# First attention: denominators computed four units ahead instead of three, and the inverting exponential one logarithm later in ScalarE's order

**Trace summary.** The page is one execution under the profiler, slowest core; times in us unless marked ns, Lnnn a source line. Parts: engine busy times, 40 slices in busy tenths (PEclk is TensorE's granted clock), DMA queues, the critical chain, the costliest instruction groups (busy, mean ns, idle before and its releaser), DMA issues. The chain is left out here.

```text
span 2623.9 us, 62371 instructions
## 1 busy us (share of the span) xinstructions
PE 2454.3 (94%) x20644; PEld 1605.9 (61%) x20644; DVE 2080.9 (79%) x6697; ACT 1997.5 (76%) x3679; POOL 1797.5 (69%) x3824
## 2 busy tenths in 40 slices
PE   5999999999999999999879989999999999989998
PEld 3677767667776766776423335554555555468887
DVE  5899889889988988998664668888888888746665
ACT  4999999999999999999424447677767767657776
POOL 4778878877887887787351237777777767746555
PEclk8999999999999999999989989999999999989999
DMA  4223223323322332232100135544554454200011
GB/s 125 66 68 85 66 58 84 85 65 66 85 67 59 83 85 66 58 77 55 44 0 0 39 78 106 108 100 92 105 109 88 103 105 96 53 1 33 25 33 41
DMA packets 104000, 181.36 MB, mean 69 GB/s; under 512 B 20672, under 2 KB 90048, under 8 KB 91584
## 3 DMA queue, kind: packets, MB, share of 16 engines
q1 hardware_dynamic: 99936, 175.80, 29.6%
q10 hardware_dynamic: 3744, 1.57, 0.3%
HBM read 116.25 MB, written 60.29 MB: 67 GB/s over the span
## 5 line engine op out<-in xcount | busy, mean ns | idle before, releaser
L928 POOL TENSOR_SCALAR ratio_scores<-ratio_scores,ratio_max_cols 128x512 f32<-128x512 f32 (+3 forms) x1024 | 542.6, 538 | 159.9 <-DVE ratio_max_cols L806 159.6
L213 PE MATMUL bank<-ratio_k_stack,ratio_q_stack 102*128 102x512 bf16 (+7 forms) x2048 | 508.9, 303 | 41.2 <-DVE ratio_max_cols L806 33.8
L1510 DVE CUSTOM_DVE_ANT_0 zeroed_unused<-bank,zeroed_drop 128x512 bf16<-128x512 f32 (+3 forms) x1024 | 440.1, 485 | 107.5 <-PE bank L213 107.4
L806 DVE CUSTOM_DVE_ANT_0 ratio_scores<-bank,ratio_scores 128x512 f32<-128x512 f32 (+3 forms) x1024 | 472.5, 490 | 22.2
L1392 ACT ACTIVATE arena<-bank 128x512 f32<-128x512 f32 x640 | 369.9, 593 | 147.7 <-PE bank L1276 146.3
L796 DVE TENSOR_TENSOR ratio_scores<-bank,ratio_inverse 128x512 f32<-128x512 f32 x640 | 436.0, 681 | 15.3 <-PE bank L213 8.9
L662 ACT ACTIVATE ratio_prob<-bank 128x512 f32<-128x512 f32 x640 | 378.7, 592 | 71.1 <-PE bank L561 69.9
L651 ACT ACTIVATE ratio_inverse<-bank 128x512 f32<-128x512 f32 x640 | 382.3, 597 | 11.9 <-PE bank L216 11.8
L561 PE MATMUL bank<-const_f_sb,ratio_scores 128*128 128x128 f32 x2560 | 386.1, 273 | 1.2 <-ACT ratio_prob L662 1.0
L655 ACT ACTIVATE ratio_inverse<-ratio_inverse 128x1024 f32<-128x1024 f32 x320 | 338.9, 1059 | 10.1
L1644 POOL TENSOR_SCALAR_AFFINE_SELECT arena<-arena 128x256 f32<-128x256 f32 (+1 forms) x640 | 229.4, 364 | 162.7 <-ACT arena L1392 160.1
(11 more groups left out here) (218 smaller groups left out, 4809.1 us busy)
## 6 DMA issues: line engine op xcount, KB each, us to landing
ratio_parts_q<-arena SPq DMA_DIRECT2D x96, 128.0 KB
ratio_parts_k<-arena SPq DMA_DIRECT2D x96, 128.0 KB
zeroed_parts_q<-shared_parts SPq DMA_DIRECT2D x96, 128.0 KB
zeroed_parts_k<-shared_parts SPq DMA_DIRECT2D x96, 128.0 KB
ratio_q_stack<-ratio_parts_q SPq DMA_DIRECT2D x31, 384.0 KB
ratio_k_stack<-ratio_parts_k SPq DMA_DIRECT2D x31, 384.0 KB
zeroed_q_stack<-zeroed_parts_q SPq DMA_DIRECT2D x31, 384.0 KB, 4.7
zeroed_k_stack<-zeroed_parts_k SPq DMA_DIRECT2D x31, 384.0 KB, 7.9
```

The source lines that it names most:

```text
L213: i = e.matmul(bank[:, off:off + w], qs[0:rows, s, hh, ib * P:(ib + 1) * P], ks[0:rows, s, hh, 0:w], start=(k == 0), stop=mask is None, sk ...
L806: i = e.tensor_tensor_reduce(seg, dot_banks[n % 2][:, at], seg, 1.0, 0.0, ALU.mult, ALU.max, mx[:, pair % M_BUFS, c:c + 1])
L928: i = e.tensor_scalar(seg, seg, -1.0, mx[:, pair % M_BUFS, c:c + 1], ALU.mult, ALU.add)
L1510: i = e.tensor_tensor_reduce(unused[:, n % 2, at], bank[:, at], drop[:, L - (ib + 1) * P:L], 1.0, 0.0, ALU.add, ALU.max, mx[:, pair % FOLD ...
```

**Old kernel.**

| | kernel before |
|---|---|
| median of three runs | 2616.9 us (2615.95 to 2619.94) |
| profiled execution, own time | 2625.67 us |
| its span | 2623.9 us |
| mean granted TensorE clock | 0.984 |
| PE busy | 2454.3 us (94%) |
| DVE busy | 2080.9 us (79%) |
| ACT busy | 1997.5 us (76%) |
| POOL busy | 1797.5 us (69%) |
| first weigh to last weigh starts (L796) | 39.7 to 1252.1 us |
| 640 to 940 us: PE, DVE, ACT, POOL busy of 300 | 286.45, 269.41, 279.20, 241.53 us |

**Task.**

```python
dot = jnp.einsum('bhid,bhjd->bhij', q, k)
q_norm_sq = jnp.sum(q * q, axis=-1, keepdims=True)
k_norm_sq = jnp.sum(k * k, axis=-1, keepdims=True)
vals = q_norm_sq + k_norm_sq.transpose(0, 1, 3, 2)
scores = dot * dot / (vals - 2.0 * dot + EPSILON) * SCORE_SCALE
scores = scores + mask[None, None, :, :]
attn = jax.nn.softmax(scores, axis=-1)
out = jnp.einsum('bhij,bhjd->bhid', attn, v)
...
return out @ w_out + b_out
```

**Change tried.** DENOM_LEAD goes from 3 to 4: TensorE's denominators and ScalarE's logarithm in slot n are of unit n+4. The exponential that inverts a pair becomes a function of its own, invert, called in even slots n for the units n+2 and n+3 behind the logarithm of unit n+4; before, it stood in the same even slot behind the logarithm of unit n+3, which it reads. Before the loop there are now four logarithms and then the exponential of the first pair; before there were two logarithms, the exponential and a third logarithm. The buffers keep their numbers (six of inverses, three shared banks). The rest of the diff renames a variable, splits a condition in two, and moves VectorE's call of stats behind calls that are active only at the end of the stage, when stats is not.

```diff
-DENOM_LEAD = 3
+DENOM_LEAD = 4
...
                 q.wait_ge(s["denoms"], n + 1)
                 q.wait_ge(s["weighed"], n - INV_BUFS + 1)
                 e.activation(inv[:, n % INV_BUFS, :], shared("denoms", n)[:, :], ACT.Ln, scale=-2.0, bias=EPS_RATIO).then_inc(s["log_den"])
-                if n % 2:
-                    both = inv[:, n % INV_BUFS - 1:n % INV_BUFS + 1, :]
-                    q.wait_ge(s["log_den"], n + 1)
-                    e.activation(both, both, ACT.Exp, scale=-1.0).then_inc(s["inverse"])
+
+            def invert(n):
+
+                both = inv[:, n % INV_BUFS - 1:n % INV_BUFS + 1, :]
+                q.wait_ge(s["log_den"], n + 1)
+                e.activation(both, both, ACT.Exp, scale=-1.0).then_inc(s["inverse"])
...
             for n in range(DENOM_LEAD):
                 inverse(n)
+            for n in range(1, DENOM_LEAD - 1, 2):
+                invert(n)
             for n in range(total + 2 * HALF_UNITS):
                 half, at = divmod(n, HALF_UNITS)
                 if 0 <= n - BACK_LAG < total:
                     exponential(n - BACK_LAG)
                 if n + DENOM_LEAD < total:
                     inverse(n + DENOM_LEAD)
+                if (n + DENOM_LEAD - 1) % 2 and DENOM_LEAD - 1 <= n + DENOM_LEAD - 1 < total:
+                    invert(n + DENOM_LEAD - 1)
```

More of the change, by code:

```diff
@@ L747, in act @@
                     keep_row(b, step // 2)
-                g, at = divmod(n - BACK_LAG - KEEP_GROUP_AT, N_UNITS)
-                if 0 <= g < total // N_UNITS and at == 0:
+                g, k = divmod(n - BACK_LAG - KEEP_GROUP_AT, N_UNITS)
+                if 0 <= g < total // N_UNITS and k == 0:
                     keep_group(g)
@@ L877, in dve @@
                     weigh(n)
+                if n < total:
                     maxima(n)
@@ L883, in dve @@
                     normal(half // 2 + 1, R_XN_AT.index(at))
-                if half % 2 and at in R_STATS_AT and half // 2 + 2 < B:
-                    stats(half // 2 + 2, R_STATS_AT.index(at))
                 if n - total in EARLY_XN:
@@ L891, in dve @@
                     keep_rank_early()
+                if half % 2 and at in R_STATS_AT and half // 2 + 2 < B:
+                    stats(half // 2 + 2, R_STATS_AT.index(at))
                 g = ratio_group_at(n, total // N_UNITS)
```

**Predicted.** The prediction took VectorE, running unit after unit, to set the first attention's time except where it waits for ScalarE at a new half's preparation. Saving 12 us over 31 halves, less about 1 us at the start, gave 2606 us, range 2594 to 2616.

**Outcome.** The edit hardly moved the run time (-0.21%).

| | before | changed |
|---|---|---|
| median, first comparison (20 executions each) | 2618.49 us (2610.86 to 2622.87) | 2613.06 us (2608.58 to 2620.97) |
| ratio, 95% interval | | 0.9979 (0.9971 to 0.9987) |
| profiled execution, own time | 2625.67 us | 2609.52 us |
| its span, granted clock | 2623.9 us, 0.984 | 2607.8 us, 0.987 |
| ACT busy over the span | 1997.5 us | 1966.5 us |

The changed kernel is faster by 0.21% (0.13 to 0.29%), 5.4 us between the medians. The profiled executions lie 16.1 us apart, but that is the distance of two single executions: the one of before (2625.67 us) is slower than each of its 20 timed ones. What the trace can give is the time of one stage, and there the first attention is 11.1 us shorter.

The account below looks back on a forecast made before the run.

Parts of the forecast that it names:

- The likeliest outcome: Whole kernel: faster by over 0.2%, chance 0.68; against 0.24 for within 0.2% and 0.08 for slower by over 0.2%.
- only VectorE's waits count: First attention: 0.14 us of ScalarE's time per pair, about 45 us over 320, mostly off the path except ahead of VectorE's waits.
- The size per half: First attention, slots of q, k, norms and partly the one before q: 0.4 us saved per half, 31 halves, 12 us.
- One microsecond lost at the start: Before the first exponential: two logarithms more, 0.49 us each, run first and cost about 1 us.
- The granted clock: Whole kernel: the prediction named no clock term in its sum of 11 us less.
- the longer lead adds no wait: First attention: a sixth inverse buffer is already free and the bank rotation keeps its order, so no wait is added.
- The feared case: Projection ends last throughout; q and k slots' two-segment denominator unit costs 0.06 us more; 62 and the start cost 5 us: 2622 us.

**Why the time fell by half of what was predicted.**

What was measured: the median fell from 2618.5 to 2613.1 us (ratio 0.9979, 0.9971 to 0.9987), 5.4 us, and in a second comparison the ratio was 0.9977 (0.9966 to 0.9989). The prediction was 11 us less, with a range of 2594 to 2616 us. The measured time lies in it, but the range was wide enough for two errors that went the same way: a saving per half that was too large, and a granted clock that the sum left out. The likeliest outcome was called faster by over 0.2%; the measured 0.21%, with an interval of 0.13 to 0.29%, leaves open on which side of that line the change lies.

**The main cause of the gain is the wait between a logarithm and the exponential that reads it.** In the first attention ScalarE takes, slot by slot, the logarithm of one unit of denominators, and in every other slot an exponential over the logarithms of a pair of units; twenty slots make a half. ScalarE starts an independent instruction about 0.48 us after a logarithm, but one that needs its result 0.62 to 0.66 us after it. In the changed order the exponential reads older logarithms than the one just ahead. With nothing but the wait for the logarithm just ahead put back, and lead and order left as changed, the halves of the first attention went from 36.90 and 38.97 us back to 37.20 and 39.27 us, and the kernel took 2622.8 us, 1.0006 (0.9995 to 1.0018) of the kernel before. The Trainium skill, "ScalarE: Activation LUTs" (What ACT_TABLE_LOAD costs), has back-to-back ACTIVATEs overlap by about 93 ns. The independent ones here overlap by 0.11 us in the kernel before (700.63 plus 0.60 us against a start at 701.12), so the trace is near it.

**That only VectorE's waits count: right.** The prediction put the saving of ScalarE's time at 0.14 us for each of 320 pairs, 45 us (measured: 0.156 us, 50 us), and said that only what lies ahead of VectorE's waits for the q, k and norms preparation is on the path. Slot by slot, 17 of 20 slots kept their length to 0.01 us; slots 2, 4 and 6 (q, k and norms) shortened by 0.15, 0.14 and 0.02 us in even halves and 0.14, 0.07 and 0.09 us in odd ones. Of the rest, 25 us became ScalarE's waiting for TensorE's transposes (69.9 to 95.0 us).

**The size per half: too large, the first step that failed.** The prediction took 0.4 us for each of 31 halves, 12 us. Measured were 0.31 us, 8.95 us over the 29 halves in the middle (1106.38 to 1097.43 us between the same weigh instructions), which makes 9.6 us for 31. The 0.4 us are nearly three full savings of 0.14 us, for q, k and the norms, and only two arrived.

For q one saving arrived (0.15 us), though not that of the slot's own exponential. In the q slot TensorE's projection ends last: it takes 1.98 us, and ScalarE now waits 0.16 us for it. The slot's own saving is lost there, and an earlier exponential counts, by the timelines the one two slots earlier: the logarithm behind it ends sooner, and so the projection that waits for that logarithm starts sooner. With the wait put back on all exponentials but those of the q, k and norms slots, the q slot alone went back to its old length (3.25 to 3.40 us).

For k and the norms together one saving arrived instead of two: 0.14 and 0.02 us in even halves, 0.07 and 0.09 us in odd ones. The rows show where the other went. First the weigh of the k slot, ScalarE's second exponential of scores after it and VectorE's norms instruction, in an even half of the kernel before, then of the changed one:

```profile
733.37 0.69 DVE L796 TENSOR_TENSOR ratio_scores<-bank,ratio_inverse 128x512 f32<-128x512 f32 x1
...
736.89 0.60 ACT L662 ACTIVATE ratio_prob<-bank 128x512 f32<-128x512 f32 x1
...
739.58 0.68 DVE L776 TENSOR_TENSOR ratio_norm_rest<-bank,ratio_n_parts 64x512 f32<-64x512 f32 x1 [0.18 <-ACT ratio_n_parts L698]
```

```profile
726.63 0.69 DVE L802 TENSOR_TENSOR ratio_scores<-bank,ratio_inverse 128x512 f32<-128x512 f32 x1
...
730.15 0.60 ACT L664 ACTIVATE ratio_prob<-bank 128x512 f32<-128x512 f32 x1 [0.20 <-PE bank L561]
...
732.68 0.68 DVE L782 TENSOR_TENSOR ratio_norm_rest<-bank,ratio_n_parts 64x512 f32<-64x512 f32 x1 [0.17 <-ACT ratio_n_parts L700]
```

The exponential of scores starts 3.52 us after the weigh in both. It waits for TensorE's transpose, 0.20 us now and 0.04 us before, so what ScalarE saved ahead of it goes no further. The norms instruction comes 6.21 us after the weigh before and 6.05 us after it now, 0.16 us for both slots. This is read from the timelines; no run separates k from the norms.

**One microsecond lost at the start: right in itself, hidden by something else.** From the first matmul of the denominators to the first weigh it took 4.21 us instead of 3.18 us. But the first half ended sooner in both traces of the changed kernel (34.1 us instead of 36.3 us), since TensorE was back at the full clock before the third slot. The two lines are the projection of that slot in the changed kernel and in the one with the wait put back everywhere:

```profile
42.70 1.93 PE L517 MATMUL bank<-arena,ratio_w_in 128*128 128x512 f32 x4
```

```profile
43.58 3.10 PE L517 MATMUL bank<-arena,ratio_w_in 128*128 128x512 f32 x4
```

This was not brought by the order of the start: with the wait back only in the last two halves the first half took 36.29 us, and with it back only in the first two, 34.25 us. The first attention as a whole was 11.1 us shorter in the changed trace, but that it matches the number predicted is chance: about 2 us of it are this earlier return.

**The granted clock, the second step that failed: the sum left it at nothing.** With 0.31 us per half the sum gives 8.6 us (9.6 less 1.0), not 5.4 us. An execution's time falls by 1.4 to 1.5 us for each 0.001 of its mean clock. At a clock of 0.985 the fits give 2621.8 us before and 2613.1 us changed, 8.7 us, close to the 8.6 us. On the one chip where both kernels' clocks are known the fits give 9.5 us. The changed kernel's executions ran at a mean clock of 0.9844 (32 of them), those of before at 0.9859 (52), which is worth 2.2 us; the means of these times lie 6.4 us apart. For the first comparison, where the 5.4 us were measured, only the changed kernel's clock is on record (a mean of 0.985). By the fit the 20 executions of the kernel before, with a mean of 2618.6 us, would have run at 0.987, an estimate; that would make up the missing 3 us, but is not shown.

In the traces the low clock sits in several places. In both changed traces TensorE fell for 3.4 us in the last half, and VectorE waited for dot products:

```profile
1222.76 0.69 DVE L802 TENSOR_TENSOR ratio_scores<-bank,ratio_inverse 128x512 f32<-128x512 f32 x1 [1.01 <-PE bank L213]
```

From the last weigh to the second attention it took 281.5 and 284.6 us, against 280.3 us before and 280.0 us with the wait everywhere. The two traces of the changed kernel lie 10.0 us apart with the same halves in the middle: 1.8 us of it before the first weigh, 3.1 us between the last weigh and the second attention, 0.6 us in the second attention, and 4.6 us behind it, where the clock averaged 0.989 in one and 0.961 in the other.

Why the changed kernel gets less clock stays open. With the wait back only in the last two halves there was no fall in the last half (29.26 instead of 30.04 us), but neither was there with it back only in the first two (28.85 us); the low clock behind the last weigh stayed (284.8 us) with the first of these, and its ratio was 0.9978 (0.9966 to 0.999). A kernel with the wait outside slots 2, 4 and 6 had half of the halves' gain; it ran at a higher clock, 0.9867, and reached the same ratio, 0.9977. At a clock of 0.985 its fit gives 2617.1 us, 4.7 us less than before. The Trainium skill, "TensorE: Matmul & The Clock Gate" (Part 1: The HAM clock gate), states that one kernel runs a different number of slow matmuls at its start from run to run, depending on the phase of the clock gate. The traces here fit that in part: the two of the changed kernel return to the full clock at the same point of the first half, and a kernel with the same order there returned later (36.29 us).

**That the longer lead adds no wait: right.** VectorE's waits for the inverses stayed one, 6.0 us before and 5.9 us changed, both at the very start, and no slot grew.

**The feared case, that the projection ends last throughout and a heavier unit costs 0.06 us: half of it came.** The projection does end last in the q slot, but this limited the gain and brought no loss. The heavier unit cost nothing that the slots show: with the wait put back everywhere, and the heavier unit still there, the q slot took 3.40 and 3.43 us, as before the change.

**What to carry to other kernels.**

An instruction that reads the result of the one just ahead of it on ScalarE cost 0.14 to 0.18 us more here than one that reads an older result; giving it an older one needs only a look at the order. Count that saving only ahead of a wait of the engine that sets the pace. Where the saving engine waits for another one between two such places, count it once for both. At each place compare it with what the next engine still has to finish: here 50 us of ScalarE's time became 9 us. For effects of a few microseconds compare one repeating stretch of the traces (here a half, which repeats to 0.01 us), and times at equal granted clock.

**What the hardware showed that I had not expected.**

- The steady stretch repeats to 0.01 us from nearly every half to the next of its kind, and between executions on two chips, while whole executions of one kernel spread over 12 us with the clock (2608.58 to 2620.97 us).
- Falls of the clock of 3.4 us at the same unit (625) in two executions of the changed kernel, and none there in five others with other waits, although one of those had the same order in that half.
- The mean granted clock differed between kernels that differ in a few waits: 0.9859 before, 0.9844 changed, 0.9843 and 0.9842 with the wait back only late or early, 0.9848 with it everywhere, 0.9867 with it outside slots 2, 4 and 6 (standard errors 0.0003 and 0.0004 for the first two, 0.0006 to 0.0008 for the others).
